# Batch 1's first normalisation as a scale in VectorE's masked sum, with its row offset added at the output

### Which function is being tuned?

```python
def _layernorm(x, axis=-1, eps=1e-05):
    m = jnp.mean(x, axis=axis, keepdims=True)
    v = jnp.var(x, axis=axis, keepdims=True)
    return (x - m) / jnp.sqrt(v + eps)

def _L0_xattn_ref(h, adj_raw, Wq, Wk, gamma_raw):       # h: context, adj_raw: layernorm(x)
    ...
    sim = jnp.einsum('bhnd,bhmd->bnm', Q, K) / (jnp.sqrt(jnp.float32(d)) * H)
    k = max(1, int(n * TOP_K_RATIO))
    threshold = jax.lax.top_k(sim, k)[0][:, :, -1:]
    sparse_mask = (sim >= threshold).astype(sim.dtype)
    A_learned = jax.nn.sigmoid(sim) * sparse_mask
    A_learned = (A_learned + jnp.swapaxes(A_learned, -1, -2)) * 0.5
    gamma = jax.nn.sigmoid(gamma_raw)
    return (1.0 - gamma) * adj_raw + gamma * A_learned

def _L0_ffn_ref(x, gate_w, w1, w2, w3, ws1, ws2, ws3):   # x: layernorm of the sum
    ...
    h = jnp.einsum('td,eid->eti', xf, w1)
    g = jax.nn.silu(h) * jnp.einsum('td,eid->eti', xf, w3)
    eo = jnp.einsum('eti,edi->etd', g, w2)
    y = jnp.einsum('etd,te->td', eo, comb)
    z = jax.nn.silu(xf @ ws1.T) * (xf @ ws3.T) @ ws2.T
    return (y + z).reshape(shape)

x = x + _L0_xattn_ref(ctx_512, _layernorm(x, axis=-1), ...)
x = x + _L0_ffn_ref(_layernorm(x, axis=-1), ...)
```

### What was edited?

For batch 1, ScalarE's pass that scales and shifts the input (`normed1`) and GpSimd's sum with the masked matrix are replaced by one VectorE operation per tile, input times scale plus masked matrix, as batch 0 had it. The row offset is left out of `x1`, on which the second normalisation does not depend, and joins in `residual2`. The second normalisation of batch 1 moves from ScalarE to VectorE. Orders move with it: VectorE reads and loads batch 1's sum of hits around `lower_up(3, 1)`, and the loads of batches 2 and 3 come earlier; `residual1(1)` comes before the product of slot 2; GpSimd computes batch 2's second normalisation ahead of batch 3's first; TensorE sums batch 1's hits behind slot 1 of batch 0.

```diff
--- before.py
+++ after.py
@@ -426,7 +426,7 @@
                 nc.gpsimd.tensor_tensor(hit[:, :], not_over[:, :], not_under[:, :], ALU.mult).then_inc(hit_ready, 1)
 
             def add_masked(b):
-                pool.wait_ge(norm1_done, b)
+                pool.wait_ge(norm1_done, b - 1)
                 pool.wait_ge(masked_ready, T * (b + 1))
                 pool.wait_ge(checked, b + 1)
                 nc.gpsimd.tensor_tensor(base[:, :, :], ln1[:, :, :], masked[:, :, :],
@@ -435,7 +435,7 @@
             def norm2(b):
                 pool.wait_ge(stats2_ready, b + 1)
                 link(nc.gpsimd.tensor_scalar(var2[:, :], mv2[:, :, 1], 1e-5, None, ALU.add))
-                if b == 0:
+                if b <= 1:
                     nc.gpsimd.tensor_tensor(rs2[:, :], var2[:, :], minus_half[:, :], ALU.pow).then_inc(rs2_ready, 1)
                 else:
                     link(nc.gpsimd.tensor_tensor(rs2[:, :], var2[:, :], minus_half[:, :], ALU.pow))
@@ -509,7 +509,6 @@
             lower_up(2, 1)
             lower_down(0)
             steps(2)
-            add_masked(1)
             lower_up(4, 0)
             lower_up(4, 1)
             norm2(1)
@@ -521,8 +520,8 @@
             gate(0, 2)
             add_masked(2)
             lower_down(2)
+            norm2(2)
             norm1(3)
-            norm2(2)
             gate(0, 3)
             gate(0, 4)
             lower_down(3)
@@ -609,7 +608,7 @@
             def normed1(b):
 
                 act.wait_ge(scale1_ready, b + 1)
-                if b >= 2:
+                if b >= 3:
                     act.wait_ge(base_ready, b)
                 for t in range(T):
                     last = nc.scalar.activation(ln1[:, t, :], x_sb[:, b, t, :], ACT.Identity, bias=bi1[b][:, t:t + 1],
@@ -760,13 +759,11 @@
             high_g(0, 0)
             silu(0, 1)
             upper_down(2)
-            normed1(1)
             silu(0, 2)
             first_balance(2)
             second_balance(2)
             tanh_logits(0)
             silu(0, 3)
-            normed2(1)
             last_pivot(2)
             silu(0, 4)
             high_z(1)
@@ -967,11 +964,15 @@
                         near_mark[t] = done[0]
                 if b == 0 and r == 1:
                     load_hits(b)
+                if b == 3 and r == 1:
+                    read_hits(b)
                 for t in range(T):
                     dve.wait_ge(dve_self, near_mark[t])
                     nc.vector.max(near[:, t, 8 * r:8 * r + 8], left[:, t, :]).then_inc(dve_self, 1)
                     done[0] += 1
                     near_mark[t] = done[0]
+                if b == 3 and r == 1:
+                    load_hits(b)
 
             def pick_kth(t):
                 return nc.vector.scalar_tensor_tensor(kth_pick[:, t, :], above[:, t, :], count[:, t:t + 1],
@@ -996,8 +997,6 @@
                     dve.wait_ge(dve_self, near_mark[t])
                     last = pick_kth(t)
                 last.then_inc(kth_ready, 1)
-                if b >= 1:
-                    load_hits(b)
                 dve.wait_ge(kth_ready, b + 1)
                 dve.wait_ge(sig_ready, b + 1)
                 for t in range(T):
@@ -1036,12 +1035,12 @@
                     dve.wait_ge(fallback[b], n)
                 nc.vector.memset(looked[:, :], 0.0).then_inc(checked, 1)
 
-            def add_masked0():
-
-                dve.wait_ge(scale1_ready, 1)
-                dve.wait_ge(masked_ready, T)
-                for t in range(T):
-                    last = nc.vector.scalar_tensor_tensor(base[:, t, :], x_sb[:, 0, t, :], sc1[0][:, t:t + 1],
+            def add_masked(b):
+
+                dve.wait_ge(scale1_ready, b + 1)
+                dve.wait_ge(masked_ready, T * (b + 1))
+                for t in range(T):
+                    last = nc.vector.scalar_tensor_tensor(base[:, t, :], x_sb[:, b, t, :], sc1[b][:, t:t + 1],
                                                           masked[:, t, :], ALU.mult, ALU.add)
                 last.then_inc(base_ready, 1)
 
@@ -1056,12 +1055,12 @@
                 dve.wait_ge(x1_ready, b + 1)
                 stats(x1[b % 3], st2, mv2, stats2_ready)
 
-            def norm2_first():
-
-                dve.wait_ge(rs2_ready, 1)
-                dve.wait_ge(stats2_ready, 1)
-                for t in range(T):
-                    nc.vector.tensor_scalar(z[:, t, :], x1[0][:, t, :], mv2[:, t, 0:1], rs2[:, t:t + 1],
+            def normed2(b):
+
+                dve.wait_ge(rs2_ready, b + 1)
+                dve.wait_ge(stats2_ready, b + 1)
+                for t in range(T):
+                    nc.vector.tensor_scalar(z[:, t, :], x1[b % 3][:, t, :], mv2[:, t, 0:1], rs2[:, t:t + 1],
                                             ALU.subtract, ALU.mult).then_inc(z_ready, 1)
 
             def low_z(b):
@@ -1145,10 +1144,10 @@
                 dve.wait_ge(down_done, index(b + 1, 0))
                 if b >= 2:
                     dve.wait_ge(out_done, 16 * (b - 1))
-                if b == 0:
+                if b <= 1:
                     for t in range(T):
-                        nc.vector.scalar_tensor_tensor(fin[0][:, t, :], ps_y[:, t * D:(t + 1) * D], bi1[0][:, t:t + 1],
-                                                       x1[0][:, t, :], ALU.add, ALU.add).then_inc(fin_ready, 1)
+                        nc.vector.scalar_tensor_tensor(fin[b][:, t, :], ps_y[:, t * D:(t + 1) * D], bi1[b][:, t:t + 1],
+                                                       x1[b][:, t, :], ALU.add, ALU.add).then_inc(fin_ready, 1)
                     return
                 nc.vector.tensor_tensor(fin[b % 2][:, :, :], x1[b % 3][:, :, :],
                                         ps_y[:, :].rearrange("p (t d) -> p t d", t=T), ALU.add).then_inc(fin_ready, T)
@@ -1185,10 +1184,10 @@
             read_hits(0)
             take_near(0, 1)
             select(0)
-            add_masked0()
+            add_masked(0)
             residual1(0)
             score_stats(2)
-            norm2_first()
+            normed2(0)
             lower_up(1, 0)
             count_above(1)
             low_z(0)
@@ -1198,13 +1197,16 @@
             take_near(1, 1)
             lower_up(3, 0)
             gate_values(0, 0)
+            read_hits(1)
             lower_up(3, 1)
-            read_hits(1)
+            load_hits(1)
             select(1)
+            add_masked(1)
+            gate_values(0, 1)
+            residual1(1)
+            gate_values(0, 2)
             norm1(2)
-            gate_values(0, 1)
-            gate_values(0, 2)
-            residual1(1)
+            normed2(1)
             route_a(0)
             route_b(0)
             low_g(0, 0)
@@ -1219,6 +1221,7 @@
             take_near(2, 1)
             read_hits(2)
             norm1(3)
+            load_hits(2)
             select(2)
             gate_values(1, 1)
             gate_values(1, 2)
@@ -1237,7 +1240,6 @@
             low_g(0, 3)
             low_g(0, 4)
             take_near(3, 1)
-            read_hits(3)
             select(3)
             gate_values(2, 0)
             gate_values(2, 1)
@@ -1476,8 +1478,8 @@
             transpose_z(0)
             keep_warm(2)
             up(0, 0)
+            up(0, 1)
             sum_hits(1)
-            up(0, 1)
             up(0, 2)
             transpose_masked(1)
             logits(0)
```

### What does the profiler show before the change?

How to read it: one execution, slowest core, us unless ns; L and a number is a source line. 1 busy time by engine, 2 the same in 40 slices (tenths; PEclk the granted TensorE clock), 3 DMA queues, 4 the chain that set the end, 5 groups by cost and what they waited for, 6 DMA issues and landing times.

```text
span 111.3 us, 2540 instructions
## 1 busy us (share of the span) xinstructions
PE 104.8 (94%) x834; PEld 101.7 (91%) x834; DVE 85.3 (77%) x276; ACT 61.2 (55%) x155; POOL 71.0 (64%) x141
## 2 busy tenths in 40 slices
PE   6999599798999999999999999999999999999990
PEld 6778499787999989999999999999999999999990
DVE  6677989899899969989649989962998877283241
ACT  4159998999797779922499054135425060154100
POOL 4036888769999799868899837663091550645700
PEclk9999999999999999999999999999999999999999
DMA  1699995000000074000005502002900037420002
GB/s 43 159 338 358 306 381 185 3 0 0 0 3 6 3 174 203 0 9 0 0 3 171 215 0 94 0 3 77 297 12 3 0 103 197 180 94 0 0 6 94
DMA packets 8159, 10.35 MB, mean 93 GB/s; under 512 B 1936, under 2 KB 6544, under 8 KB 8144
## 3 DMA queue, kind: packets, MB, share of 16 engines
q1 hardware_dynamic: 7776, 10.13, 28.5%
q10 hardware_dynamic: 368, 0.04, 0.3%
HBM read 9.09 MB, written 1.08 MB: 91 GB/s over the span
## 4 chain that ended last, share of the span: by engine, by line
PE 79%; POOL 12%; DVE 4%; issue 3%; POOLq 0%; DVEq 0%
PE ps_h L1411 23%; PE ps_u L1411 22%; PE ps_y L1439 20%; PE ps_a L1439 3%; PE ps_c L1358 3%; PE ps_u L1284 2%; POOL up_lo L353 2%; PE ps_b L1341 1%; PE ps_a L1329 1%; PE ps_h L1293 1%; PE ps_c L1300 1%; POOL rs L373 1%; DVE st L872 1%; POOL not_over L422 1%; POOL dev L407 1%
## 5 line engine op out<-in xcount | busy, mean ns | idle before, releaser
L454 POOL TENSOR_TENSOR gc<-prod,weights 128x512 f32<-128x512 f32 x16 | 26.8, 1686 | 18.0 <-DMA weights<-gates 9.0
L701 ACT ACTIVATE sil<-ps_h 128x512 f32<-128x512 f32 (+1 forms) x20 | 10.7, 546 | 14.3 <-PE ps_h L1411 14.3
L1439 PE MATMUL ps_y<-dn_hi,g_hi 128*128 128x256 f32 x63 | 18.0, 286 | 0.0
L1439 PE MATMUL ps_y<-dn_hi,g_lo 128*128 128x256 f32 x63 | 17.7, 281 | 0.0
L1439 PE MATMUL ps_y<-dn_lo,g_hi 128*128 128x256 f32 x63 | 17.7, 281 | 0.0
L712 ACT ACTIVATE g_hi<-gc 128x512 fp32r<-128x512 f32 x16 | 9.7, 629 | 12.4 <-POOL gc L454 12.4
L1140 DVE TENSOR_TENSOR g_lo<-gc,g_hi 128x512 fp32r<-128x512 f32 x16 | 13.0, 831 | 3.6 <-ACT g_hi L712 3.5
L1411 PE MATMUL ps_h<-z_hi,up_hi 128*128 128x256 f32 x70 | 14.6, 290 | 0.0
L1411 PE MATMUL ps_h<-z_lo,up_hi 128*128 128x256 f32 x70 | 14.1, 283 | 0.0
L1411 PE MATMUL ps_u<-z_hi,up_hi 128*128 128x256 f32 x70 | 14.0, 282 | 0.0
L1284 PE MATMUL ps_u<-ones 128*128 128x128 f32 x90 | 13.1, 297 | 1.0 <-POOL ones L459 1.0
(11 more groups left out here) (210 smaller groups left out, 252.1 us busy)
## 6 DMA issues: line engine op xcount, KB each, us to landing
weights<-gates SPq DMA_DIRECT2D x8, 512.0 KB, 4.5
x_sb<-in_x SPq DMA_DIRECT2D x4, 256.0 KB, 6.1
up_raw<-in_w1t SPq DMA_DIRECT2D x4, 256.0 KB, 5.8
up_raw<-in_w3t SPq DMA_DIRECT2D x4, 256.0 KB, 6.0
dn_raw<-in_w2t SPq DMA_DIRECT2D x4, 256.0 KB, 6.3
out_x<-fin SPq DMA_DIRECT2D x3, 256.0 KB, 2.1
out_x<-fin SPq DMA_DIRECT2D x2, 128.0 KB, 1.7
ctx_sb<-in_ctxT SPq DMA_DIRECT2D x1, 192.0 KB, 3.8
```

The lines of the kernel that those rows point to most:

```text
L454: nc.gpsimd.tensor_tensor(gc[k % 2][:, :].rearrange("p (n t q) -> p n t q", n=2, t=T), prod[s][:, :].rearrange("p (n t q) -> p n t q", n=2 ...
L701: nc.scalar.activation(sil[i % 2][:, :w], ps_h[i % 2][:, :w], ACT.Silu).then_inc(silu_ready, 1)
L1439: last = nc.tensor.matmul(dst[:, t * D:(t + 1) * D], g[s][:, tok], w[:, e, :], start=(s == 0 and first and m == 0), stop=(s == SLOTS - 1 a ...
```

### How long did it take before?

| what | value |
| --- | --- |
| time, median of 3 runs | 113.33 us (113.06 to 113.62) |
| the profiled execution's own time | 113.09 us |
| its span | 111.3 us |
| TensorE matmul (PE) | 104.8 us, 94% |
| VectorE (DVE) | 85.3 us, 77% |
| GpSimd (POOL) | 71.0 us, 64% |
| ScalarE (ACT) | 61.2 us, 55% |
| chain that ended last | PE 79%, POOL 12%, DVE 4%, issue 3% |

### What was expected?

From about 26 us TensorE, almost without a gap, was taken as the bound. About 0.15 us of head start passes on; VectorE's +1.2 us against about 1.0 slack leaves +0.1 net: 113.4 us, range 112.8 to 114.0.

### Faster or slower?

Change in run time: +2.4%.

The changed kernel took 115.68 us (median of 6 runs, 115.11 to 116.73), the kernel before 113.03 us (6 runs, 112.65 to 113.62): a ratio of 1.024, 95% interval 1.019 to 1.029. The forecast was 113.4 us with a range of 112.8 to 114.0. In all that follows the medians are of all runs, while ratios and their intervals leave out runs more than 1.5% above the fastest of the same kernel.

What follows compares the result with a forecast made beforehand.

Steps and rivals of the forecast that it cites:

- The head start ends at slot 2: TensorE, batch 0: slot 1 starts about 0.7 us earlier, slot 2 waits for VectorE's product of slot 0; about 0.15 passes on.
- The path: VectorE's added work delays its product of batch 0's slot 3, so the next batch's first matmul starts late: +0.1 us.
- slack of 1.13 us: Between VectorE's product of slot 3 (ended 38.96) and the next batch's first matmul (40.09); about 1.0 after the earlier start.
- The idle of 1.11 us behind that product: VectorE's idle for z_hi after the product of slot 3, claimed to swallow the rest of VectorE's delay.
- The size of the added work: VectorE, 28 to 39 us: masked sum 0.88 us, second normalisation 0.74, less a pause of 0.45: +1.2 us.
- The pause of 0.45 us at the register load: VectorE's pause behind the pick, claimed lost because the register load moves behind a long operation.
- Later orders change little: The changed orders later in the kernel were claimed to change little; no size was given.

### Why was the prediction wrong?

The change made the kernel 2.4% slower, 115.68 us against 113.03, where 113.4 was forecast. Counted from the first transposes of `z` to TensorE's last piece of work, the changed kernel took 2.36 us more. Undoing its parts divides that by the traces: 0.97 us for a collision of VectorE and GpSimd and 0.62 us for GpSimd's new order, each undone alone (together, with the old place of batch 2's register load, 1.57 us), and 0.66 us more for the second normalisation on VectorE; 0.13 us are left with all of these undone. The main cause is that work moved to VectorE just where TensorE waits for VectorE's products, and that its largest piece, the masked sum of batch 1 (`add_masked`), took 1.94 us instead of 0.92 because GpSimd ran a large subtraction at the same time.

- **The head start ends at slot 2: right.** TensorE's sum of batch 1's hits moved behind slot 1 of batch 0, which was to free 0.7 us and pass on 0.15. Slot 1 started 0.9 us earlier, but slot 2 waits for VectorE's product of slot 0. Slot 2 started 0.13 us earlier; with this part of the change alone the kernel took 113.08 us, a ratio of 1.000.
- **The path was right.** The forecast said that the work added to VectorE would delay its product of batch 0's slot 3, whose banks batch 1's slot 0 needs, beyond a slack of 1.13 us. TensorE does stand 0.58 us at this place in the changed kernel. The idle of 1.11 us behind that product, which was to swallow the rest of VectorE's delay, was not long enough: VectorE's next operation (`low_z`) began 1.27 us later than before.
- **The size of the added work was wrong, and this is the main error.** VectorE was to need 1.2 us more ahead of that product; in the changed kernel the product began 2.46 us later. The masked sum was priced at 0.88 us, by the masks, which ran while GpSimd did steps of a few numbers each. Taking GpSimd's sum off batch 1 moved its next two large subtractions up into VectorE's masked sum. Its second tile took 1.50 us instead of 0.48. With GpSimd's two operations held back until the masked sum was done, both tiles took 0.92 us and the end came 0.97 us earlier, at 114.60 us. The Trainium skill's page "SBUF — State Buffer" (section "Who interferes with whom") says that a VectorE instruction with two SBUF inputs contends with a GpSimd instruction that reads SBUF, and that the order of issue decides which of them blocks. The trace agrees: the first tile began ahead of GpSimd's subtraction, which then took 1.46 us instead of 1.29; the second began after it and ended at 33.53, 0.28 us behind the subtraction's end. The product behind it, with one operand in PSUM, kept its 0.67 us beside the next subtraction. The trace of the kernel before held a sign of this price: VectorE's pick of batch 2 (`pick_kth`), 0.21 us of work in batch 1, took 0.70 us there and ended 0.04 us behind GpSimd's gates.
- **Even without the collision the sum was too small.** Against the +1.2 us of VectorE time that was forecast ahead of the product, +1.5 came: with GpSimd held back, its old order and the old place of batch 2's register load together, the product of slot 3 still began 17.57 us behind the first transposes, against 16.06 before. The pause of 0.45 us at the register load (`load_hits`), counted as saved whole, gave back only 0.23: batch 1's masks began 7.72 us behind that point instead of 7.95. The slack of 1.13 us was also counted up to the product's end, while 0.14 us pass from there to the matmul's start. So slot 0 came 0.52 us late where 0.1 was forecast. Putting the second normalisation back on ScalarE as well removed it, and the kernel took 113.22 us, level with before.
- **"Later orders change little" was wrong: 0.62 us.** The forecast put the later orders at next to nothing without a reason, the swap of batch 2's second and batch 3's first normalisation on GpSimd among them. Batch 3's first normalisation had filled GpSimd's wait for batch 2's statistics. Behind it, its 2.1 us stand between that answer and the gate of batch 0's slot 3, the gate lets VectorE's product of batch 1's slot 3 go, and that product lets TensorE into batch 2. With the old order alone TensorE's wait of 0.55 us there was gone and the end came 0.62 us earlier by the traces; the time, 115.37 us, lies within the spread of the changed kernel's runs.
- **What stays open.** Moving batch 2's register load back behind the pick changed the end by 0.05 us. VectorE's first pick of batch 2 ends 0.03 or 0.04 us behind GpSimd's gates in each of the eight traces; that the gates hold it is read from this, and no run took them away. Nor did a run take the masked sum back off VectorE; with it there and the other parts named here undone, the kernel was level with before.

### What carries over to other kernels?

Price an operation by a row in which the same neighbours run, and ask what the other engine will do in the moment that the change leaves free: taking an operation off GpSimd moves its next one up, perhaps into the very operation that was added to VectorE. A small operation that runs long in the trace before, as the pick of batch 2 did (0.70 us instead of 0.21), is worth a look at what the neighbours did at that moment. Where engines have fixed programs, filling a wait with work that nobody awaits can be worth as much as a shorter path (0.62 us here); before an order is swapped, ask whose wait the moved work filled. And a head start is worth what the next bank or buffer lets through, which one look at the slot after it shows.

### What did the runs show of the hardware?

- Two VectorE operations with two SBUF inputs, started while GpSimd ran a large SBUF operation, ended shortly behind that one: a 128x256 tile took 1.50 us instead of 0.48 and ended 0.28 us behind GpSimd's subtraction, and a 128x16 pick took 1.19 us instead of 0.22 and ended 0.04 us behind GpSimd's gates. For the tile, holding GpSimd back brought the 0.48 back; for the pick no run did.
- With the register load ahead of the pick, VectorE showed an idle of 0.81 us marked "issue" and a pick of 0.32 us in place of the pick of 1.19. The pick ended 0.04 us behind GpSimd's gates in both; whether the load or the gates made the idle is not shown.
- Before any changed instruction runs, the same program can differ: batch 0's score matmuls, begun within 0.2 us of each other, ended almost 1 us apart between traces, which is why positions here are counted from a point behind them.
